# A quarter of the scratch for the descriptors of GpSimd's indirect transfers, in a graph network with a mixture of experts

## Chip, cores and metric

One core of a Trainium2 chip. The metric is the device time of one execution in microseconds; the time before is the median of 3 runs.

## What is computed

The input x is 64 graphs of 128 nodes with 128 features, with one adjacency matrix `adj` (128 x 128) for all. The reference, cut to what matters:

```python
def _slconv(x, adj, S, W):
    support = jnp.einsum('bnf,fh->bnh', x, W)
    return jnp.einsum('nm,bmh->bnh', adj * S, support)
# graph part, S = adj: 128 -> 256 -> 512 -> 128 features
h = relu(_slconv(layernorm(x), adj, adj, W1))
h = relu(_slconv(h, adj, adj, W2))
x = x + _slconv(h, adj, adj, W3)
# experts, 8 of them, the two best of each token (8192 tokens)
t = layernorm(x)
probs = softmax(t @ router_w.T)
rw, re = top_k(probs, 2);  rw = rw / max(rw.sum(-1), 1e-12)
out = t
for e in range(8):
    out = out + combine[:, e:e+1] * (gelu(t @ w1[e] + b1[e]) @ w2[e] + b2[e])
return x + out
```

## The kernel before, in words

The engines are programmed by hand, each with its own list of instructions in a fixed order, and wait for each other by semaphores. The tokens are worked on in 16 groups of 4 graphs (512 tokens).

*Graph part and routing.* For each group TensorE computes the three graph layers; ScalarE and VectorE take the products out of the PSUM. GpSimd computes the scales of both layer norms (`first_scales`, `second_scales`: L498, L500, L506, L509), the power for the gates (`power`, L528) and the residual (`residual`, L517). VectorE picks each token's two experts and finds its place among the tokens with the same pair of experts (28 pairs); the last step of that is `dest` at L739. Then GpSimd writes the group's rows to their places in the DRAM tensor `sorted_rows`: `place_rows`, four indirect scatters of 128 rows of 1040 bytes, one for each graph, two groups behind the graph layers. This is done for the first 15 groups.

*Block stage.* The sorted tokens are worked on in 87 blocks of 128, each with one pair of experts. SyncE loads a block's rows and its first weights (`load_block`, up to 24 blocks of rows and 8 of weights ahead). TensorE turns the block, multiplies it with the first matrices (L1111), ScalarE applies gelu (L958), TensorE multiplies with the second (L1124), and VectorE weighs and adds: `block_sum` at L821, `block_out` at L826. GpSimd then writes the 128 rows of `block_out` to their tokens' places in the output: `store_block`, an indirect store. There are 24 buffers of `block_rows` and of `block_out`; a store gives both back. The 16th group is not sorted; it goes through all 8 experts densely, in pieces that stand between the blocks (one expert every 9 blocks, TensorE L1146 and L1151, VectorE L720).

GpSimd's two kinds of indirect transfer, all of which use the scratch of which the change speaks (60 and 87 transfers):

```python
# place_rows(group): L535 to L540
for b in range(B):
    nc.gpsimd.indirect_dma_start(
        out=sorted_rows,
        out_offset=bass.IndirectOffsetOnAxis(ap=dest[group % 2][:, b:b + 1], axis=0),
        in_=rows[r][:, b, :], in_offset=None,
    ).then_inc(rows_placed[r], DONE)
# store_block(j): L544 to L549
pool.wait_ge(block_done, j + 1)
nc.gpsimd.indirect_dma_start(
    out=out, out_offset=bass.IndirectOffsetOnAxis(
        ap=block_rows[r][:, ID_AT:ID_AT + 1].bitcast(u32), axis=0),
    in_=block_out[r][:], in_offset=None, bounds_check=TOKENS - 1, oob_is_err=False,
).then_inc(block_stored[r], DONE)
```

GpSimd's order at the passage from groups to blocks is: the scatters of group 13, `second_scales(15)`, store 0, `power(14)`, store 1, the four scatters of group 14, store 2, `power(15)`, and then the stores 3 to 86 one after the other. GpSimd runs in order: what stands behind a transfer waits until GpSimd has issued it, though not until it has landed. At the end SyncE waits for the last store of each of the 24 buffers (L449).

The scratch is made by the object that holds the program: bytes reserved at address 0 of each SBUF partition, 16384 unless another size is given. The tensors of the kernel lie behind it.

## Time and profile before

| | |
|---|---|
| median of 3 runs | 418.77 us (418.62 to 419.15) |
| the profiled execution | 417.74 us |
| its span, first to last instruction | 416.0 us |
| mean granted clock of TensorE | 0.987 |
| TensorE busy | 380.1 us |
| GpSimd busy | 235.9 us, of which 85.3 in indirect stores and 58.8 in indirect scatters |

The rows come from the profiled execution. PE is TensorE, PEld its weight loads, DVE VectorE, ACT ScalarE, POOL GpSimd, SP SyncE; a q behind the name is the engine's queue. A line L545 is line 545 of the kernel. The span is shorter than the execution's own time by what lies around the first and the last instruction. A DMA's busy time on POOL is the time in which GpSimd issues it; the landing is counted from the start of the issue.

### The profile page before, as it was taken

The numbers are of one execution on the slowest core, as the hardware profiler recorded it, in microseconds if no ns is written. First come the engines' busy times: TensorE is split into PE (matmuls) and PEld (weight loads), VectorE is DVE, ScalarE is ACT, GpSimd is POOL, SyncE is SP. The second block draws the span as 40 slices with busy tenths as digits, with TensorE's granted clock in tenths as the row PEclk, the third lists the DMA queues.
The fourth block names the chain that finished last, engine by engine and source line by source line (L and its number), as shares of the span: only waits on it lengthen the run. The fifth ranks groups of instructions, "written<-read, shape, count | busy, mean of one in ns | idle before, by whom it ended". The sixth has DMA issues, their size and how long they took to land.

```text
span 416.0 us, 9343 instructions
## 1 busy us (share of the span) xinstructions
PE 380.1 (91%) x2771; PEld 346.3 (83%) x2771; DVE 243.9 (59%) x1114; ACT 213.4 (51%) x511; POOL 235.9 (57%) x332
## 2 busy tenths in 40 slices
PE   5599999999999999999999999979789799999970
PEld 5488989989989989989989988868678599999970
DVE  2615277577577577567577557699445455566550
ACT  2245545545545545545544544455356466676650
POOL 5171246465565465465465453566767457677671
PEclk9999999999999999999999999999999999999996
DMA  6029002022022022022021011686898789888810
GB/s 211 2 72 341 27 26 78 14 65 78 20 59 78 14 65 77 14 65 78 14 64 53 13 41 51 186 250 193 262 306 235 209 251 266 239 225 240 225 27 0
DMA packets 42799, 49.24 MB, mean 118 GB/s; under 512 B 6865, under 2 KB 37266, under 8 KB 42747
## 3 DMA queue, kind: packets, MB, share of 16 engines
q1 hardware_dynamic: 35070, 34.84, 30.6%
q0 software_dynamic: 5664, 11.94, 8.0%
q10 hardware_dynamic: 2016, 1.86, 1.3%
q8 instruction: 23, 0.38, 0.4%
q14 instruction: 26, 0.21, 0.2%
HBM read 32.53 MB, written 17.85 MB: 121 GB/s over the span
## 4 chain that ended last, share of the span: by engine, by line
PE 79%; DVE 5%; SPq 5%; issue 3%; ACTq 2%; DMA 2%; POOL 1%; ACT 1%; POOLq 0%; DVEq 0%
PE chain_ps L1061 13%; PE pair_ps L1013 8%; PE pair_ps L1014 7%; PE pair_ps L1015 7%; PE pair_ps L1041 7%; PE pair_ps L1124 6%; PE h_ps L1111 6%; PE ax_ps L1022 3%; PE route_ps L1082 3%; PE h_ps L1031 3%; PE h_ps L1033 2%; PE h_ps L1032 2%; PE ax_ps L1102 2%; PE pair_ps L1120 2%; PE turn_ps L1074 1%
## 5 line engine op out<-in xcount | busy, mean ns | idle before, releaser
L545 POOL DMA_INDIRECT out_dram<-block_out,block_rows x87 | 85.3, 981 | 37.4 <-DVE block_out L826 19.3
L536 POOL DMA_INDIRECT sorted_rows<-rows,dest x60 | 58.8, 980 | 67.3 <-DVE dest L739 53.6
L934 ACT ACTIVATE h_t<-pair_ps 128x512 f32<-128x512 f32 x64 | 38.3, 598 | 86.8 <-PE pair_ps L1015 84.8
L1061 PE MATMUL chain_ps<-w_sb,h_t 128*128 128x128 f32 x512 | 67.5, 275 | 0.0
L1061 PEld LDWEIGHTS chain_ps<-w_sb,h_t 128*128 128x128 f32 x512 | 64.8, 191 | 2.8
L958 ACT ACTIVATE block_hid<-h_ps,block_up 128x128 f32<-128x128 f32 x174 | 54.4, 365 | 12.8 <-PE h_ps L1111 12.0
L1013 PE MATMUL pair_ps<-ah_hi,w_hi 128*128 128x512 f32 x128 | 55.4, 433 | 4.0 <-DVE a_lo L594 3.3
L821 DVE SCALAR_TENSOR_TENSOR block_sum<-pair_ps,block_rows 128x128 f32<-128x128 f32 x87 | 30.4, 350 | 45.2 <-PE pair_ps L1124 42.6
L1124 PE MATMUL pair_ps<-down_sb,block_hid 128*128 x348 | 54.5, 279 | 0.4 <-ACT block_hid L958 0.4
L1111 PE MATMUL h_ps<-block_xt,block_up 128*128 128x128 f32 x348 | 53.9, 278 | 0.0
L1014 PE MATMUL pair_ps<-ah_lo,w_hi 128*128 128x512 f32 x128 | 50.9, 397 | 0.0
L1015 PE MATMUL pair_ps<-ah_hi,w_lo 128*128 128x512 f32 x128 | 50.7, 396 | 0.0
L1124 PEld LDWEIGHTS pair_ps<-down_sb,block_hid 128*128 128x128 f32 x348 | 45.6, 191 | 2.3 <-issue 0.9
L1111 PEld LDWEIGHTS h_ps<-block_xt,block_up 128*128 128x128 f32 x348 | 45.7, 191 | 2.1 <-issue 2.0
L594 DVE TENSOR_TENSOR ax_lo<-ax_ps,ax_hi 128x512 fp32r<-128x512 f32 x16 | 11.1, 692 | 52.6 <-ACT ax_hi L919 52.6
L950 ACT ACTIVATE block_xt<-ax_ps 128x128 f32<-128x128 f32 x87 | 24.0, 276 | 32.8 <-PE ax_ps L1102 21.7
L500 POOL TENSOR_TENSOR rstd<-var,neg_half 128x4 f32<-128x4 f32 x32 | 32.9, 1027 | 2.5
L826 DVE SCALAR_TENSOR_TENSOR block_out<-pair_ps,block_rows,block_sum 128x128 f32<-128x128 f32 x87 | 30.5, 351 | 3.1
L1102 PE MATMUL ax_ps<-ident,block_rows 128*128 128x128 f32 x87 | 24.6, 282 | 8.0 <-ACT block_xt L950 5.1
L1041 PE MATMUL pair_ps<-a_t,h 128*128 128x128 f32 x256 | 31.6, 276 | 0.0
L498 POOL TENSOR_TENSOR var<-moments,eps 128x4 f32<-128x4 f32 x32 | 6.5, 204 | 43.9 <-DVE moments L583 43.9
L1013 PEld LDWEIGHTS pair_ps<-ah_hi,w_hi 128*128 128x128 f32 x128 | 24.5, 192 | 8.3 <-issue 3.4
(161 smaller groups left out, 735.6 us busy)
## 6 DMA issues: line engine op xcount, KB each, us to landing
block_rows<-sorted_rows SPq DMA_DIRECT2D x87, 130.0 KB, 3.0
block_up<-in_pair_up SPq DMA_DIRECT2D x87, 129.0 KB
x_sb<-in_x SPq DMA_DIRECT2D x16, 256.0 KB, 3.1
down_sb<-in_pair_down SPq DMA_DIRECT2D x1, 3584.0 KB, 15.1
sorted_rows<-empty_rows SPq DMA_DIRECT2D x15, 130.0 KB, 4.6
sorted_rows<-empty_rows ACTq DMA_DIRECT2D x14, 130.0 KB
out_dram<-block_out,block_rows POOLq DMA_INDIRECT x87, 3.3
sorted_rows<-rows,dest POOLq DMA_INDIRECT x60, 2.7
```

The source lines that it names most:

```text
L536: nc.gpsimd.indirect_dma_start(out=sorted_rows, out_offset=bass.IndirectOffsetOnAxis(ap=dest[group % 2][:, b:b + 1], axis=0), in_=rows[r][ ...
L545: nc.gpsimd.indirect_dma_start(out=out, out_offset=bass.IndirectOffsetOnAxis(ap=block_rows[r][:, ID_AT:ID_AT + 1].bitcast(u32), axis=0), i ...
L934: nc.scalar.activation(h2_t[:, j, :], pair_ps[j % 2][:], ACT.Relu).then_inc(h2_ready, 1)
L958: last = nc.scalar.activation(block_hid[j % 2][:, t * P:(t + 1) * P], block_hid_ps[j % 2][:, t * P:(t + 1) * P], ACT.Gelu, bias=block_up[u ...
L1013: nc.tensor.matmul(dst, w_hi, v_hi, start=start, stop=False)
L1014: nc.tensor.matmul(dst, w_hi, v_lo, start=False, stop=False)
L1015: return nc.tensor.matmul(dst, w_lo, v_hi, start=False, stop=stop)
L1041: last = nc.tensor.matmul(pair_ps[k][:, b * P:(b + 1) * P], h1[:, b, k * P:(k + 1) * P], a_t[:], start=True, stop=True)
L1061: last = nc.tensor.matmul(chain_ps[:, b * F:(b + 1) * F], h2_t[:, j, b * P:(b + 1) * P], w3_sb[:, j, :], start=(j == 0 and b == 0), stop=( ...
L1102: nc.tensor.transpose(block_xt_ps[:, 0:P], block_rows[r][:, 0:F], ident[:]).then_inc(block_turned, 1)
L1111: last = nc.tensor.matmul(block_hid_ps[j % 2][:, t * P:(t + 1) * P], block_up[u][:, t * P:(t + 1) * P], block_xt[j % 2][:], start=True, st ...
L1124: last = nc.tensor.matmul(y[:, t * F:(t + 1) * F], block_hid[j % 2][:, t * P:(t + 1) * P], down_sb[:, bass.ds(pair, 1), t * F:(t + 1) * F] ...
```

## The change

The object that holds the program is made with a scratch of 4096 bytes in each partition in place of 16384. Nothing else is changed; each engine has the same instructions in the same order (1563 rows for TensorE, 670 for VectorE, 346 for ScalarE, 206 for GpSimd, 415 for SyncE before and after).

```diff
--- before.py
+++ after.py
@@ -1265,7 +1265,7 @@
         "up": up.transpose(1, 0, 2).reshape(features, -1),
         "b1": b1.T,
     }
-    nc = bacc.Bacc("TRN2", target_bir_lowering=False, num_devices=1)
+    nc = bacc.Bacc("TRN2", target_bir_lowering=False, num_devices=1, dynamic_dma_scratch_size=4096)
     arrays, args = {}, []
     for name, a in laid_out.items():
         a = np.ascontiguousarray(a)
```

## Rows read from the trace of the kernel before

**Rows 1.** The page, busy us (share of the span) and instructions of each engine.

```profile
PE 380.1 (91%) x2771; PEld 346.3 (83%) x2771; DVE 243.9 (59%) x1114; ACT 213.4 (51%) x511; POOL 235.9 (57%) x332
```

**Rows 2.** The page, the chain that ended last, share of the span by engine.

```profile
PE 79%; DVE 5%; SPq 5%; issue 3%; ACTq 2%; DMA 2%; POOL 1%; ACT 1%; POOLq 0%; DVEq 0%
```

**Rows 3.** Windows: us, busy us and instructions of each engine; PEclk, DMA share, GB/s.

```profile
285.00:325.00 40.00, 33.40 (x249) 29.04 (x249) 22.65 (x85) 19.92 (x68) 27.50 (x28) 1.00 0.87 257
325.00:392.00 67.00, 65.01 (x525) 59.74 (x526) 37.83 (x112) 44.27 (x146) 44.43 (x46) 1.00 0.84 236
...
408.00:416.00 8.00, 0.00 (x0) 0.00 (x0) 0.00 (x0) 0.00 (x0) 0.00 (x0) 0.52 0.00 0
```

**Rows 4.** Chain that ended last, 402 us to the end: start us, us, what.

```profile
402.77 0.72 PE pair_ps L1124 x4
...
403.90 0.36 DVE block_out L826
...
406.96 0.98 POOL out_dram L545
```

**Rows 5.** Both kinds of transfer: ns min/median/max, starts; landings of the stores.

```profile
L545 POOL DMA_INDIRECT out_dram<-block_out,block_rows x87: 975/978/1117, 273.9 to 407.0; - x87
...
L536 POOL DMA_INDIRECT sorted_rows<-rows,dest x60: 956/961/1198, 64.5 to 284.0; - x60
...
DMA to landing us min/median/max: 2.7/3.3/5.0
```

**Rows 6.** The stores up to 362 us, and those from 363 us on.

```profile
L545 POOL DMA_INDIRECT out_dram<-block_out,block_rows x53: 975/978/1117, 273.9 to 360.7; - x53
...
L545 POOL DMA_INDIRECT out_dram<-block_out,block_rows x34: 975/978/986, 362.4 to 407.0; - x34
```

**Rows 7.** GpSimd in order of time, 358 to 370 us: start, us, what [idle before].

```profile
360.68 0.98 POOL L545 DMA_INDIRECT out_dram<-block_out,block_rows  x1 [0.31 <-DVE block_out L826]
362.45 0.99 POOL L545 DMA_INDIRECT out_dram<-block_out,block_rows  x1 [0.79 <-DVE block_out L826]
...
366.59 0.98 POOL L545 DMA_INDIRECT out_dram<-block_out,block_rows  x1 [0.59 <-issue]
```

**Rows 8.** VectorE in order of time, the block_out of these two stores.

```profile
359.97 0.35 DVE L826 SCALAR_TENSOR_TENSOR block_out<-pair_ps,block_rows,block_sum 128x128 f32<-128x128 f32 x1
...
365.45 0.35 DVE L826 SCALAR_TENSOR_TENSOR block_out<-pair_ps,block_rows,block_sum 128x128 f32<-128x128 f32 x1
```

**Rows 9.** GpSimd from its last long wait on; 12 stores follow the first row.

```profile
391.57 0.97 POOL L545 DMA_INDIRECT out_dram<-block_out,block_rows  x1 [1.29 <-DVE block_out L826]
...
399.27 0.98 POOL L545 DMA_INDIRECT out_dram<-block_out,block_rows  x1 [0.30 <-DVE block_out L826]
...
405.68 0.98 POOL L545 DMA_INDIRECT out_dram<-block_out,block_rows  x1 [0.30 <-issue]
```

**Rows 10.** VectorE, two blocks one after the other near the end.

```profile
399.73 0.35 DVE L826 SCALAR_TENSOR_TENSOR block_out<-pair_ps,block_rows,block_sum 128x128 f32<-128x128 f32 x1
...
400.84 0.35 DVE L826 SCALAR_TENSOR_TENSOR block_out<-pair_ps,block_rows,block_sum 128x128 f32<-128x128 f32 x1
```

**Rows 11.** GpSimd around the scatters of group 7.

```profile
177.95 0.96 POOL L536 DMA_INDIRECT sorted_rows<-rows,dest  x1 [0.30 <-issue]
179.72 0.19 POOL L498 TENSOR_TENSOR var<-moments,eps 128x4 f32<-128x4 f32 x1 [0.80 <-DVE moments L583]
```

**Rows 12.** GpSimd's power behind the first store, and its first reader on VectorE.

```profile
274.95 1.07 POOL L528 TENSOR_TENSOR second<-euler,gap 128x4 f32<-128x4 f32 x1
...
277.91 0.15 DVE L665 TENSOR_TENSOR tops<-top_first,second 128x8 f32<-128x8 f32 x1
```

**Rows 13.** GpSimd's stores at 317 and 325 us.

```profile
317.52 0.98 POOL L545 DMA_INDIRECT out_dram<-block_out,block_rows  x1 [0.30 <-issue]
...
325.58 0.98 POOL L545 DMA_INDIRECT out_dram<-block_out,block_rows  x1 [1.81 <-DVE block_out L826]
```

**Rows 14.** Landings of the stores after 392 us.

```profile
DMA to landing us min/median/max: 3.2/3.4/3.6
```

## Prediction

> **What bounds the kernel now.** I read the page first, from the shares of the engines to the chain that ended last. TensorE is busy for 380.1 of 416.0 us [rows 1] and carries 79% of the chain [rows 2]; GpSimd, the only engine whose instructions use the scratch, is on 1% of it. Then I read the windows of the block stage: between 325 and 392 us TensorE is busy for 65.0 of 67 us; from 285 to 325 us it is busy for 33.4 of 40 while the DMA engines are at 0.87 [rows 3]. In the stretch after 392 us the chain of waits is read in order of time: TensorE until 403.5 us, two VectorE operations until 404.3, and then GpSimd alone, with the last indirect stores, until 407.9 [rows 4]. Behind that lie about 8 us in which no engine works (408 to 416 us, [rows 3]), the last landing and the waits of SyncE and the block's end.
>
> So a delay on GpSimd can cost time in two ways only: it makes TensorE or VectorE wait somewhere, or it moves the last store. GpSimd issues 60 indirect scatters and 87 indirect stores, 147 transfers, each some 0.96 to 0.98 us long [rows 5]. Back to back they come every 1.28 us: 0.98 and an idle 0.30 [rows 9]. Since TensorE finishes a block in about 1.11 us where nothing else is put between blocks (VectorE's block_out at 399.73 and at 400.84, [rows 10]), GpSimd falls behind in such runs and catches up where the last group's dense work comes between them. From 392 us to the end it never catches up: its last store starts at 406.96, although that block's result was there at 403.90 + 0.35 = 404.25 us. The normal distance between that end and a store on an idle GpSimd is 0.79 us (365.45 + 0.35 = 365.80 against a start at 366.59, [rows 7, 8]), so GpSimd is 1.9 us late at the end. **The last dozen stores are the one place where GpSimd's time is the kernel's time.**
>
> **What a smaller scratch can change.** No instruction is added, removed or moved, on any engine. The scratch holds the descriptors of transfers under way. Two things follow: tensors in the SBUF lie 12,288 bytes lower, and the scratch is used up four times as often.
>
> *Addresses.* The move is the same for all tensors and keeps every distance between them. I cost it at nothing: no row shows a duration that depends on an address. The 87 stores, from 24 pairs of buffers at different offsets, take 975 ns at the least and 978 in the median [rows 5]. Bounds: 0 in both directions within what the runs scatter, 418.62 to 419.15 us.
>
> *Use of the scratch.* At 4096 bytes can it be too small for what is under way? A transfer lands in 5.0 us at most, 3.3 in the median [rows 5]; at a spacing of 1.28 us that is four at once. How many fit into the present scratch is to be read from the trace, if filling it leaves a mark. It does, I think, once. I went through all 87 stores and compared each start with the end of its own block_out on VectorE and with the end of the GpSimd instruction before it. Each one is explained by 0.79 us behind the first or 0.30 behind the second, or follows a wait of another kind in the first few blocks. One is not: the store at 362.45 us. Its data was ready at 359.97 + 0.35 = 360.32 [rows 8], GpSimd was free at 360.68 + 0.98 = 361.66 [rows 7], so it should have started at 361.96. It came 0.49 us late, and it is also the longest of the 34 that are left, 986 ns where the median is 978 [rows 6]. By count it is store 54 (53 lie before it, [rows 6]), and with the 60 scatters transfer 114 of 147. My reading: 113 transfers fill 16384 bytes, and at the 114th GpSimd stops to take back what has finished. That is 145 bytes of a partition for each transfer. After this stop none of the remaining 33 shows another, so one stop frees the whole scratch, or nearly.
>
> The Trainium skill, "DMA: Bandwidth & Descriptors", sections on terms and on the descriptor swizzle, says that a descriptor is 16 bytes and that a transfer to 128 partitions takes 9 read and 9 write descriptors on each DMA engine; its section "SWDGE vs HWDGE vs iDMA" puts them in rings in the SBUF. If a ring has one partition's bytes, 1024 / 9 is 113 whole transfers, which is what the trace shows, and 256 / 9 is 28.
>
> With a quarter of the scratch, 113 / 4 gives a stop about every 28 transfers: at the 29th, 57th, 85th, 113th and 141st. Five stops, where there was one. Cost of each on GpSimd: 0.49 us (the row above). What covers them:
>
> - *29th*, first scatter of group 7, at 174.09 us. The four scatters end at 178.91 and GpSimd then idles 0.80 us, waiting for VectorE [rows 11]. Covered.
> - *57th*, the first store, at 273.9. Behind it stands the power, 274.95 to 276.02, which VectorE needs at 277.91 [rows 12]: 1.89 us to spare. Covered; without that cover it would delay the last scattered rows, and TensorE.
> - *85th*, at 317.52. GpSimd is behind by then, and waits for VectorE for 1.81 us before the store at 325.58 [rows 13]. Covered.
> - *113th*, at 360.68: it replaces the present stop at the 114th. Either is made up before 366.59, where GpSimd waits for VectorE again [rows 7]. Difference zero.
> - *141st*, at 399.27, in the last run, which has no idle time above 0.30 [rows 9]. Not covered: **the last store moves from 406.96 to 407.45, and the end with it, +0.49 us.** Nothing is queued behind these stores but the end of the program.
>
> The block_out and block_rows buffers that a store gives back are 24 deep, some 27 us even at 1.11 us a block; half a microsecond late is no wait there.
>
> Sum against the profiled execution: 417.74 + 0.49 = 418.2 us. That execution lies 1.0 us under the median of the runs shown, 418.77, so in terms of the median I forecast 418.77 + 0.49 = 419.26, **419.2 us**, +0.1%. Bounds of a stop: below, 0.49 / 4 = 0.12 us if its time goes by the transfers that are taken back (28 in place of 113); above, 2.1 us as in the first rival. A measurement of this kernel can tell about 0.2%, 0.84 us, from no change, so the forecast is no change that can be told.
>
> **Rivals.**
>
> 1. *The stop waits for a landing (slower).* If GpSimd can go on only when the newest transfer has landed, the price is the landing time less the spacing. The landings after 392 us have a median of 3.4 us [rows 14], so 3.4 - 1.28 = 2.1 us at the 141st, the end at 416.0 + 2.1, the median 420.9. For it: a small scratch would make such waits frequent, and this mechanism decides as soon as one stop falls among the last 12 stores. Against it: the stop in the trace ended 362.45 - 360.68 = 1.77 us after the newest transfer started, less than the shortest landing, 2.7 us [rows 5]. A wait for the second newest (3.05 us before) is not excluded; its price in the last run would be 3.4 - 2 x 1.28 = 0.8 us, still beside the bound of 0.2%. The Trainium skill, "DMA: Bandwidth & Descriptors", section "Anatomy of one DMA", gives about 2.0 us from start to completion, most of it the receipt of the write; by that estimate the wait for the newest would be 2.0 - 1.28 = 0.7 us. Chance of this rival, for the newest: 0.08.
> 2. *Each transfer pays once the small scratch has been filled (slower).* 0.49 us on all of the about 84 stores from 285 us on makes the spacing 1.77 us and GpSimd the bound: 84 x 1.77 = 149 us in place of 121.7, 27 us more, 446 us. Against it: 33 transfers after the 114th without a stop. Chance 0.02.
> 3. *No stop in the last run, or a small one (same).* The change may not do what I take it to do (the scratch may not be what the 0.49 us is from), the stops may be shifted so that the last falls before 391.57, where the idle 1.29 us before the store [rows 9] takes up the whole stop, or a stop costs 0.12 us. For it: if transfers under way stay in the scratch at a stop, the spacing is some 26 and not 28, and the last stop could move to about the 135th. The time is then 418.8. Chance 0.30.
> 4. *Something with the addresses or the order of transfers makes it faster.* Nothing in the rows speaks for it, beyond that TensorE waits for rows from 285 to 325 us, where a chance shift of stores against loads at a DMA share of 0.87 can move its waits either way by a few tenths: 418.0. Chance 0.05.
>
> The forecast's own mechanism, one uncovered stop of about half a microsecond, has 0.55.
>
> **How the numbers follow.** Forecast 0.55 at 419.2, rival 3 0.30 at 418.8, rival 1 0.08 at 420.9, rival 4 0.05 at 418.0, rival 2 0.02. The runs before lie within 0.5 us of each other (418.62 to 419.15), and I allow as much to either side of a case for another set of runs. From below, 418.8 - 0.5 = 418.3 takes in rival 3 and leaves out rival 4; above, 419.2 + 0.8 for a wait in place of a stop, and scatter, gives 420.4 and leaves out rivals 1 and 2. Slower by over 0.2% (above 419.6): rivals 1 and 2, 0.10, and a seventh of the forecast's own case, 0.08, so 0.18. Faster by over 0.2% (below 417.9): 0.05. Within 0.2%: 0.77.
>
> **What would show it.** In the profile of the changed kernel the 147 transfers keep their 0.96 to 0.98 us. The idle time before the 29th, 57th, 85th, 113th and 141st (one or two to either side, if transfers under way stay in the scratch) is 0.49 us longer than VectorE and the 0.30 us explain; the one at the 114th is gone. The last store starts about 3.2 us behind the end of its block_out where it was 2.7. TensorE's busy time and its waits before 392 us stay as they are. It is wrong if stops of 1 us or more appear, if they stand at each transfer, if there is none at the 29th, or if the end moves by over 0.8 us while the stores' spacing is as before.

## The result

With 4096 bytes of scratch the kernel takes 414.25 us (median of 4 runs, 413.51 to 415.99) against 418.96 us before (4 runs); the ratio is 0.9885, 95% interval 0.9857 to 0.9912. It is faster by 4.8 us or 1.15%, where I had forecast 419.2 us and no change. The profiled execution took 415.99 us with a span of 414.3.

The page and the windows of the changed kernel, in the columns of [rows 1 to 3]:

```profile
PE 383.1 (92%) x2771; PEld 349.3 (84%) x2771; DVE 243.9 (59%) x1114; ACT 213.7 (52%) x511; POOL 236.3 (57%) x332
...
PE 81%; DVE 5%; SPq 5%; issue 3%; ACTq 1%; POOL 1%; ACT 1%; DMA 1%; POOLq 0%; DVEq 0%
```

```profile
285.00:325.00 40.00, 33.03 (x241) 28.80 (x240) 21.35 (x81) 19.75 (x66) 27.06 (x28) 0.96 0.84 241
325.00:392.00 67.00, 63.92 (x503) 58.58 (x502) 36.78 (x109) 42.76 (x140) 43.06 (x45) 0.97 0.84 237
```

Nothing here has become shorter. The block stage is even behind: in each of the two windows the granted clock of TensorE fell once from 2.4 to 1.2 GHz (0.96 and 0.97 in the mean, 1.00 in [rows 3]). The change doesn't bring this each time: a second trace of the changed kernel (`s4096_again` below) has it in one window only, and its last store starts at 407.95 us. The last two pieces of the chain, and VectorE's last block_out:

```profile
409.29 1.28 POOLq L93
...
410.87 0.98 POOL out_dram L545
```

```profile
407.78 0.35 DVE L826 SCALAR_TENSOR_TENSOR block_out<-pair_ps,block_rows,block_sum 128x128 f32<-128x128 f32 x1
```

The last store starts 3.9 us later than before (410.87 against 406.96, [rows 4]) and yet the span is 1.7 us shorter. So the gain lies behind the last store. There stands an instruction that I had not looked for: the drain with which GpSimd closes the block of all engines. (A drain is an instruction put behind an engine's work to see it finished.) It has line L93, in the list of the queue's instructions: how many, duration in ns, start in us. Before:

```profile
L93 POOLq DRAIN  x1: 10952/10952/10952, 404.8 to 404.8; - x1
```

After:

```profile
L93 POOLq DRAIN  x1: 5302/5302/5302, 408.7 to 408.7; - x1
```

Its record starts two stores ahead of the last one, when it enters the queue, so its end is what is to be read: 404.8 + 10.95 = 415.8 us before, 7.8 us behind the last store's end at 407.94; 408.7 + 5.30 = 414.0 after, 2.2 us behind 411.85. **5.6 to 5.7 us less.** SyncE's own list of waits says the same from the other side. SyncE had seen every store land and stood at the block's end, before the change from 409.9 us on. Its arrival there and its wait:

```profile
L93 SPq DRAIN  x1: 7/7/7, 409.9 to 409.9; - x1
...
SPq L93 <- PEq L93: 6.1, 1, 6.1
```

After:

```profile
SPq L93 <- PEq L93: 0.4, 1, 0.4
```

(TensorE's queue is named since it stands in the same wait for GpSimd.) Before, all data was in DRAM 6.1 us ahead of the end, and everything waited for this drain.

The stops that I had forecast are partly there. The first scatter of group 7, transfer 29, started 0.59 us later behind VectorE's result than those of the groups beside it (1.41 us against 0.82). Here is that scatter, and behind it GpSimd's next instruction of another kind:

```profile
175.23 1.04 POOL L536 DMA_INDIRECT sorted_rows<-rows,dest  x1 [4.14 <-issue]
...
180.27 0.19 POOL L498 TENSOR_TENSOR var<-moments,eps 128x4 f32<-128x4 f32 x1 [0.20 <-DVE moments L583]
```

The idle 0.80 us behind the four scatters of [rows 11] is down to 0.20: the stop was covered. There was another of 0.57 us at transfer 49, and smaller ones of about 0.2 us in the block stage at transfers 81, 91, 116 and 126, each time where GpSimd had been idle or nearly so. At the 57th, 85th and 113th, which I had named, there was none, nor at the 141st, as far as a stop shows. In the last run of stores there is none: the last store starts 410.87 - (407.78 + 0.35) = 2.74 us behind its block_out, where it was 2.71.

### The profile page after: what moved, and what is told of

Read it like the earlier page. It is cut to its first block, busy times and chain, and to the rows that moved or that the text cites. A ratio compares the mean times of both kernels' runs of the same rounds, so it can differ in the third digit from the quotient of the medians.

```text
span 414.3 us, 9343 instructions
## 1 busy us (share of the span) xinstructions
PE 383.1 (92%) x2771; PEld 349.3 (84%) x2771; DVE 243.9 (59%) x1114; ACT 213.7 (52%) x511; POOL 236.3 (57%) x332
## 4 chain that ended last, share of the span: by engine, by line
PE 81%; DVE 5%; SPq 5%; issue 3%; ACTq 1%; POOL 1%; ACT 1%; DMA 1%; POOLq 0%; DVEq 0%
PE chain_ps L1061 13%; PE pair_ps L1013 8%; PE pair_ps L1015 7%; PE pair_ps L1014 7%; PE pair_ps L1041 7%; PE pair_ps L1124 7%; PE h_ps L1111 7%; PE ax_ps L1022 3%; PE route_ps L1082 3%; PE h_ps L1031 3%; PE ax_ps L1102 2%; PE h_ps L1033 2%; PE h_ps L1032 2%; PE pair_ps L1120 2%; PE turn_ps L1074 1%
## 5 line engine op out<-in xcount | busy, mean ns | idle before, releaser
L1124 PE MATMUL pair_ps<-down_sb,block_hid 128*128 x348 | 55.4, 283 | 0.2 <-ACT block_hid L958 0.2
L1111 PE MATMUL h_ps<-block_xt,block_up 128*128 128x128 f32 x348 | 55.4, 283 | 0.0
L1111 PEld LDWEIGHTS h_ps<-block_xt,block_up 128*128 128x128 f32 x348 | 47.2, 197 | 2.2 <-issue 2.0
L1124 PEld LDWEIGHTS pair_ps<-down_sb,block_hid 128*128 128x128 f32 x348 | 46.8, 195 | 2.1 <-issue 0.6
```

Source lines behind the costliest of these rows:

```text
L1111: last = nc.tensor.matmul(block_hid_ps[j % 2][:, t * P:(t + 1) * P], block_up[u][:, t * P:(t + 1) * P], block_xt[j % 2][:], start=True, st ...
L1124: last = nc.tensor.matmul(y[:, t * F:(t + 1) * F], block_hid[j % 2][:, t * P:(t + 1) * P], down_sb[:, bass.ds(pair, 1), t * F:(t + 1) * F] ...
```

## The experiments

"Behind the last store" is, in all that follows, the end of the closing drain less the end of the last store.

### Other sizes of the scratch

```diff
-    nc = bacc.Bacc("TRN2", target_bir_lowering=False, num_devices=1, dynamic_dma_scratch_size=4096)
+    nc = bacc.Bacc("TRN2", target_bir_lowering=False, num_devices=1, dynamic_dma_scratch_size=12288)
```

and likewise with 8192 and 2048. A, B and C are theories of what the drain's time goes by. Expected:

> The time went behind the last store: GpSimd's closing drain ends 7.83 us behind the last store's end with 16384 bytes and 2.17 us with 4096. Theory A (the drain goes through the transfers issued since the last stop that freed the whole scratch: 34 of them at 16384, 7 at 4096; 0.70 us + 0.21 us each): 12288 bytes hold 85 transfers, one stop at the 86th, 62 left at the end, drain 13.7 us behind the last store, the kernel some 6 us slower than before. Theory B (the drain's cost goes by the size of the scratch, 0.28 us + 0.46 us per 1024 bytes, because it looks through it all or because it is kept nearly full): 5.8 us behind the last store, the kernel 2 us faster than before. Theory C (the drain has nothing to do with the scratch, the difference was chance): 7.8 or 2.2.

> Theory A: 56 transfers fit, stops at the 57th and 113th, 35 left, drain 8.0 us behind the last store, time as before. Theory B: 4.1 us, 3.7 us faster than before. Theory C: 7.8 or 2.2.

> Theory A: 14 transfers fit, 7 left at the end as with 4096, drain 2.2 us behind the last store. Theory B: 1.2 us, or the landing of the last store where that is later (about 1.1 us behind its end). A price of stops: if each stop cost 0.49 us on GpSimd, two or three of the last 12 stores would stop and the last store would start 1.0 to 1.5 us later against its block_out than with 16384 bytes (2.71 us there, 2.74 with 4096).

Their closing drains, in this order:

```profile
L93 POOLq DRAIN  x1: 10188/10188/10188, 406.0 to 406.0; - x1
```

```profile
L93 POOLq DRAIN  x1: 7458/7458/7458, 409.0 to 409.0; - x1
```

```profile
L93 POOLq DRAIN  x1: 4917/4917/4917, 407.3 to 407.3; - x1
```

With last stores that end at 409.19, 412.12 and 410.53 us, that is 7.0, 4.3 and 1.7 us behind them. Theory A (13.7 and 8.0 us at 12288 and 8192) has fallen: the last stop before the end had not emptied the scratch. Theory C has fallen too. Theory B is near at 8192, but 1.2 us too low at 12288. The times follow the drain: ratio 0.998 (0.9947 to 1.0013) at 12288, 0.9917 (0.9889 to 0.9945) at 8192 and 0.9869 (0.9808 to 0.9931) at 2048, which in microseconds is 0.8, 3.5 and 5.5 less, against drains that are 0.8, 3.5 and 6.1 shorter. The stops stood at transfer 86 with 12288 bytes (0.97 us) and at 57 and 119 with 8192 (0.64 and 0.71 us). The last store at 2048 bytes was 2.90 us behind its block_out, 0.2 more than before and not the 1.0 to 1.5 that a full stop at every 14th transfer would give.

### The price of a drain by itself

The kernel before with an extra drain on GpSimd, where it waits for VectorE anyway:

```diff
+                if s - 2 == 7:
+                    nc.gpsimd.drain()
                 if 2 <= s:
                     place_rows(s - 2)
```

> Scratch 16384 as before, with one more drain on GpSimd ahead of the scatters of group 7, when 28 transfers have been issued and all have landed over 6 us ago. It measures the drain's own price. Theory A: 28 x 0.21 = 5.9 us. Theory B as a look through the whole scratch: 7.5 us; as a cost by the transfers not taken back, some 66 ns each (5.66 us over about 85 transfers): 1.9 us. Theory C: under 0.3 us. The closing drain: by theory A the scratch is filled at the 142nd transfer and 6 are left, 2.0 us; by the others 7.8 us, or some less.

```profile
L565 POOLq DRAIN  x1: 2605/2605/2605, 171.0 to 171.0; - x1
```

2.6 us, although all 28 transfers had landed long before. So it is not a wait for landings. Neither theory had the number: 28 x 0.21 is 5.9, 28 x 0.066 is 1.9. That made theory D: a drain retires the transfers that still stand in the scratch, some 0.09 us each. The closing drain stayed at 7.8 us. Two more kernels split price and size, one with the same drain in a scratch of 4096 bytes, one with 16384 bytes and three drains. Each of the three was run once (420.42, 412.82 and 421.82 us), and only their drains and stops are read here, not their times:

> Scratch 4096 with the one more drain ahead of the scatters of group 7, when 28 transfers have been issued and nothing has yet been freed. Theory D: the same 2.6 us as with 16384 bytes, since the same 28 transfers stand there; then no stop at the 29th (the scatter starts 0.82 us behind its dest, where it was 1.41 us in the changed kernel), and the closing drain again near 2.2 us. Theory E: a quarter of 2.6 us.

> Scratch 16384, two drains one behind the other ahead of group 7 and a third ahead of group 10. Theory D: 2.6 us with 28 transfers standing, 0.17 us with none (as the drain at the start of the program), and with 12 standing 0.17 + 12 x 0.087 = 1.2 us. Theory E: all three the same. Closing drain: 119 or fewer stand behind the first, 107 behind the third, which is under the 113 that fit, so no stop and by theory D 107 x 0.087 = 9.3 us behind the last store, more than the 7.83 us of the kernel before.

The drain with 4096 bytes, and the first two and the third of the other kernel:

```profile
L565 POOLq DRAIN  x1: 2605/2605/2605, 170.6 to 170.6; - x1
```

```profile
L565 POOLq DRAIN  x1: 2603/2603/2603, 170.9 to 170.9; - x1
...
L566 POOLq DRAIN  x1: 41/41/41, 173.6 to 173.6; - x1
...
L568 POOLq DRAIN  x1: 1286/1286/1286, 218.3 to 218.3; - x1
```

The size in bytes has no part in it (theory E has fallen), and the number of transfers has: 28 cost 2.60 us, 12 cost 1.29, none 0.04. **Each costs (2.60 - 1.29) / 16 = 0.082 us, beside some 0.3 us.** Of these 0.3 us most is no part of the drain: as at the block's end, its record starts when it enters the queue, while the instruction before it still runs. These are the instructions ahead of the drain with 28 and of the one with 12:

```profile
170.97 0.20 POOL L509 TENSOR_TENSOR offset<-neg_mean,rstd 128x4 f32<-128x4 f32 x1
...
218.29 0.20 POOL L509 TENSOR_TENSOR offset<-neg_mean,rstd 128x4 f32<-128x4 f32 x1
```

From their ends the drains took 2.3 and 1.1 us, which is 0.082 us for each transfer and about 0.1 us or less beside it.

With the drain ahead of group 7 there was then nothing to free at transfer 29, and the stop of 0.59 us was gone, at 4096 bytes:

```profile
174.44 1.04 POOL L536 DMA_INDIRECT sorted_rows<-rows,dest  x1 [3.56 <-DVE dest L741]
```

The kernel with three drains ended with more transfers standing than the kernel before, and its closing drain was longer, 8.8 us behind the last store (9.3 expected, and 107 x 0.082 is 8.8). It had no stop: where GpSimd had been idle, a store started the usual 0.8 us behind the end of its block_out (L831 in this kernel), as here at 328.60 against 327.80 us. By count its scratch never held more than 107.

```profile
327.45 0.35 DVE L831 SCALAR_TENSOR_TENSOR block_out<-pair_ps,block_rows,block_sum 128x128 f32<-128x128 f32 x1
...
328.60 0.98 POOL L545 DMA_INDIRECT out_dram<-block_out,block_rows  x1 [2.29 <-DVE block_out L831]
```

### Larger than needed

> Theory D, from the runs so far: the closing drain retires one by one the transfers that still stand in the scratch, some 0.09 us each (2.61 us for 28 landed ones in the run with a drain ahead of group 7), and a full scratch is freed in pieces and so stays nearly full: about 90 stood at the end with 16384 bytes (7.83 us), 25 with 4096 (2.17 us). 32768 bytes hold all 147: no stop, the drain ends 147 x 0.088 = 13 us behind the last store and the kernel is some 5 us slower than before. Theory E (the drain goes by the size of the scratch in bytes, 0.3 us and 0.46 us per 1024): 15 us, 7 us slower. Theory F (some bound on the number of transfers below 147 applies): less than 13 us, with a stop before the end.

The closing drain was 7.8 us behind the last store, as with 16384 bytes, and the ratio to the kernel before 0.9993 (0.9974 to 1.0013). This run also moves all tensors, by 16384 bytes the other way, and leaves the drain as it was: the time stays within 0.3%, so a move of the addresses alone is worth nothing that can be told here. Theories D (13 us) and E (15 us) had the number wrong; F holds, a bound on the number of transfers. Its mark is one stop, at transfer 129:

```profile
386.31 0.98 POOL L545 DMA_INDIRECT out_dram<-block_out,block_rows  x1 [0.30 <-issue]
388.41 0.98 POOL L545 DMA_INDIRECT out_dram<-block_out,block_rows  x1 [1.12 <-DVE block_out L826]
```

GpSimd was free at 387.29, so the store was due at 387.60; it came 0.8 us late. 128 transfers had been issued by then.

How many stand at the end? By 0.082 us each and 0.1 us beside it, 7.83 us are 94 transfers with 16384 bytes, 7.0 are 84 with 12288, 4.3 are 52 with 8192 and 2.2 are 25 with 4096; with 32768 bytes it is 94 again. 113, 85, 56 and 28 fit, and 128 in the last case, so a scratch that has once been full is still filled to 73 to 99% at the end. By how much a stop empties it stays open. If it freed a quarter of the room each time (28, 21, 14 and 7 transfers), 91, 84, 49 and 28 would be left, within 3 of these counts, but the stops do not stand where they then should: with 8192 bytes every 14 from the 57th on, so at the 99th, and with 4096 bytes every 7 from the 29th on. GpSimd was idle before the 99th transfer with 8192 bytes, and it started at its usual 0.80 us behind its block_out (344.71 + 0.35); the stop was at the 119th, due at 373.28:

```profile
344.71 0.35 DVE L826 SCALAR_TENSOR_TENSOR block_out<-pair_ps,block_rows,block_sum 128x128 f32<-128x128 f32 x1
...
345.86 0.98 POOL L545 DMA_INDIRECT out_dram<-block_out,block_rows  x1 [1.24 <-DVE block_out L826]
...
373.99 0.98 POOL L545 DMA_INDIRECT out_dram<-block_out,block_rows  x1 [1.01 <-DVE block_out L826]
```

### Smaller still

> 7 transfers fit. Theory D: the closing drain is bounded by the last landing, 1.2 to 1.8 us behind the last store (1.72 with 2048 bytes). Seven transfers at 1.28 us are 9 us of room against landings of at most 5.3 us, so no stop waits for a landing; each transfer pays for one retired, 0.11 us where GpSimd has just been woken, none seen where the stores follow one another. Time 413 to 415 us, the same as with 2048 bytes. A rival: with so little room GpSimd waits for landings from 285 to 390 us, where they take up to 5 us, and stops of 1 us and more appear there; it is then slower than with 2048 bytes.

> 3 transfers fit. If GpSimd waits for a landing when nothing that stands in the scratch has landed, a store can start only when the third before it has landed: 3 x 1.28 = 3.85 us against landings of 2.7 to 5.3 us from 285 to 392 us, so stops of up to 1.5 us appear there and the spacing of stores rises above 1.28 us where landings take over 3.85 us; GpSimd falls far behind, the time is 3 to 40 us above that of 4096 bytes. If it does not wait, the closing drain is 1.2 to 1.4 us and the time that of 1024 bytes.

1024 bytes: ratio 0.9857 (0.9799 to 0.9915), closing drain 1.4 us behind the last store, extra idle times of 0.11 us and none of 1 us. The first expectation holds, the rival's stops did not come. But the drain is no longer what the end waits for. It ended at 411.7 us, and SyncE, which waits for the last landing, came to the block's end only at 412.2:

```profile
L93 SPq DRAIN  x1: 7/7/7, 412.2 to 412.2; - x1
```

With 2048, 1024 and 512 bytes alike the span ends 2.1 to 2.2 us behind the last store (8.1 before, 2.4 with 4096), so a scratch under 2048 bytes has nothing more to win there. 512 bytes: ratio 1.0035 (1.0008 to 1.0062), slower than before, although the closing drain is only 1.2 us. GpSimd's waits with 512 bytes, in total, times, longest:

```profile
POOL sorted_rows L536 <- issue: 44.6, 44, 3.7
...
POOL out_dram L545 <- issue: 23.9, 61, 2.1
```

The fourth scatter of a group now waits 2 to 3.7 us for room, every time, and the last store comes 6.8 us behind its block_out. This is my first rival, the wait for a landing, and here is the size from which it decides: three transfers of room. Here are the third and fourth scatter of one group, and the landing of the third:

```profile
130.56 0.96 POOL L536 DMA_INDIRECT sorted_rows<-rows,dest  x1 [0.31 <-issue]
...
133.60 0.96 POOL L536 DMA_INDIRECT sorted_rows<-rows,dest  x1 [2.08 <-issue]
...
DMA to landing us min/median/max: 2.5/2.5/2.5
```

The first of the group had landed by 130.7 us, the third at 133.1, and the fourth started 0.5 us behind that. It is so in all nine groups whose landings the trace has: the fourth starts 0.5 to 0.6 us behind the landing of the third and 3.0 to 4.0 us behind that of the first. So GpSimd waited there for the newest transfer, where I had expected a wait for the oldest.

### Fewer transfers standing, with the scratch as it was

All runs that shortened the closing drain had also moved every address. The next two kernels keep 16384 bytes and drain GpSimd in the block stage, the first ahead of store 19, the second ahead of stores 19 and 40:

```diff
             for j in range(3, BLOCKS):
+                if j == 19:
+                    nc.gpsimd.drain()
                 store_block(j)
```

> Scratch 16384 as before, one more drain on GpSimd ahead of store 19, where GpSimd idles and 79 transfers stand. Theory D (the closing drain retires the standing transfers, 0.30 us + 0.082 us each, and that alone is what the change saved): the added drain takes 0.3 + 79 x 0.082 = 6.8 us on GpSimd, or more by a landing under way, which the 24 buffers of block_out cover and GpSimd makes up over the next 50 blocks; 68 transfers stand at the end, no stop at the 114th, the closing drain ends 5.9 us behind the last store where it was 7.8: 1.9 us off the kernel, ratio 0.9955. If what the smaller scratch brought was something else (the addresses, the place of the descriptors), the time stays as before or grows.

> A further drain ahead of store 40, with 21 standing: 2.0 to 4 us (landings take up to 5 us there) on GpSimd, made up before the end if the blocks leave GpSimd the time. 47 stand at the end: closing drain 4.2 us behind the last store, 3.6 us less than before, ratio 0.991 to 0.993 by theory D, as with 8192 bytes. If GpSimd does not catch up, the last store is late by what is left.

The added drain of the first kernel, then the two of the second:

```profile
L575 POOLq DRAIN  x1: 7725/7725/7725, 308.6 to 308.6; - x1
```

```profile
L575 POOLq DRAIN  x2: 5567/6958/8350, 308.8 to 344.0; - x2
```

Their records, too, start before the store ahead of them is done. In the first kernel that store is:

```profile
308.87 0.98 POOL L545 DMA_INDIRECT out_dram<-block_out,block_rows  x1 [0.83 <-DVE block_out L828]
```

In the second the two are:

```profile
308.99 0.98 POOL L545 DMA_INDIRECT out_dram<-block_out,block_rows  x1 [0.92 <-DVE block_out L828]
...
344.39 0.98 POOL L545 DMA_INDIRECT out_dram<-block_out,block_rows  x1 [0.31 <-issue]
```

From the end of that store the drains took 316.33 - 309.85 = 6.5 us in the first kernel, and 7.2 and 4.2 us in the second, where I had expected 6.8 (79 transfers standing) and 2 to 4 (21 standing). The first kernel's last store was again 2.8 us behind its block_out: GpSimd had made up the delay. The closing drain ended 5.6 us behind it and the ratio is 0.9975 (0.9953 to 0.9996). In the second GpSimd did not quite catch up (3.7 us behind), the closing drain was 3.9 us, the ratio 0.9935 (0.9909 to 0.9960). With 68 and 47 transfers standing at the end, 0.082 us each is 5.6 and 3.9 us: the price holds for the closing drain too. In microseconds the kernels are 1.0 (0.2 to 2.0) and 2.7 (1.7 to 3.8) faster. Their closing drains are 2.2 and 3.9 us shorter, and the second's last store is 0.95 us later. So at 16384 bytes time is gained by lowering the number that stands, with every address where it was; for the second kernel it is what the drain and the late store add up to, for the first the gain expected from the drain, 2.2 us, lies just above the interval, and what took the rest is open.

### Which size is best

> The changed kernel again, beside the next three on one chip. Closing drain 2.2 us behind the last store; ratio to the kernel before 0.987 (5.66 us less in the drain is 1.35%, some tenths of a us may be given back in stops).

> Closing drain 1.7 us behind the last store, the last store 0.16 us later against its block_out than with 4096: in sum 0.3 us less than with 4096, which a measurement can hardly tell.

> Closing drain 1.4 us, last store 0.2 us later against its block_out than with 4096: in sum 0.5 us less than with 4096, at or under what can be told.

Ratios to the kernel before, all on one chip: 0.9885 (0.9861 to 0.9910) with 4096 bytes, 0.9862 (0.9841 to 0.9882) with 2048, 0.9886 (0.9858 to 0.9913) with 1024. The intervals overlap. Nothing was found that is measurably better than the change. The expected ratio of 0.987 for 4096 bytes lies inside its interval.

## Why the prediction was wrong

- **What was missed.** The step that failed is in the first part: "Behind that lie about 8 us in which no engine works (408 to 416 us, [rows 3]), the last landing and the waits of SyncE and the block's end." I counted these 8 us as a constant. They were the second piece of GpSimd's time on the path, a drain of 7.8 us, of which only about 1.9 us were needed for the landings (SyncE stood at the block's end from 409.9 us on, 1.9 us behind the last store's end at 407.94). With 4096 bytes the drain took 2.2 us. "The last dozen stores are the one place where GpSimd's time is the kernel's time" is false for this reason. The windows told that no engine was busy, and a drain isn't counted as busy; the chain ended with the last store and had the drain's line only in a piece of 1.28 us ahead of that store, as after the change. The list of queue instructions at L93, or SyncE's wait of 6.1 us for the block's end, would have.
- **The stop at transfer 114, and why it is there.** That filling the scratch leaves a mark, and that the mark moves with its size, was right: the first stop stands at transfer 86 with 12288 bytes, at 57 with 8192, at 29 with 4096, and at 129 with 32768, where the bound of 128 applies. With the drain ahead of group 7 it was gone at 114 and at 29. The Trainium skill, "DMA: Bandwidth & Descriptors", sections on terms and on the descriptor swizzle, has a descriptor of 16 bytes and 9 of them on each DMA engine for a transfer to 128 partitions. An estimate from this is 28 transfers in 4096 bytes, 56 in 8192 and 85 in 12288; the stops at the 29th, 57th and 86th agree. There is also a smaller mark, the 0.99 us of transfers 86, 114 and 143 at 4096 bytes and of 114 at 16384. These are the first past 3, 4 and 5 times 256 / 9, and past 1024 / 9: where by this rule the ring begins anew, which I infer. Other traces bear it out: with 2048 bytes the 0.99 us stand at 72, 86, 100, 114 and 143, and the kernel with one extra drain at 16384 bytes has them at 114 although it doesn't stop there. So the 986 ns that I took for a second sign of the stop were not one.
- **"One stop frees the whole scratch, or nearly"** was wrong, and it was the link that mattered twice. The proof that I gave, no further stop among the 33 transfers behind, was weak: a stop shows only where GpSimd has been idle or where it is long. By the closing drains of five sizes the scratch stays about three quarters full or more, with 94 transfers where 113 fit in the kernel before.
- **"+0.49 us at the 141st".** Measured: 2.74 against 2.71 us behind the block_out, +0.03. Of the five stops forecast only the one at the 29th shows; those at 49, 81, 91, 116 and 126 were not forecast. The cover worked: in spite of the stops at 29 and 49 the first store started at 274.5 and 273.5 us in the two traces with 4096 bytes, where it was 273.9.
- **Rivals.** The wait for the landing of the newest transfer is real, but at 512 bytes, not at 4096. The stop at each transfer appeared as 0.11 us at 1024 and 2048 bytes where GpSimd had been idle, a quarter of the price I gave it, and cost 0.2 us at the end. Rival 3's "no stop in the last run" is what came, and its time was wrong since it, too, took the stretch behind the last store as fixed. Rival 4 ended on the right side by luck: its 418.0 us is 3.8 us too high, and its reason, addresses or the order of transfers, is not what gave the time.
- **The sum, as it should have been.** Drain 7.83 to 2.17 us, -5.66; last store +0.03; gives -5.6 us. Measured: 418.96 x 0.0115 = 4.8 us, and 4.8 again in the second set of runs. The 0.8 us between lies inside the interval (0.9857 gives 6.0 us), and I have not found a place for it.

## What to carry to other kernels

Look at what stands behind the last instruction: a stretch in which no engine is busy can be the work of a drain, which no busy share shows and the chain here did not end with, and SyncE's wait at the block's end gives it away. GpSimd's indirect transfers cost 0.08 us each once more when they are retired; a large scratch puts that off until the end, where nothing covers it, a small one has it done in between, under other work. The least size that helps here is the one that holds all transfers in flight with some to spare: 7 were enough at a spacing of 1.28 us and landings of up to 5.6 us, 3 were not. Below 2048 bytes there was nothing left to gain, since the end then waits for the last landing.

## What the runs showed of the hardware

- A drain on GpSimd takes 0.082 us for each transfer that stands in the scratch, though it has long landed, and 0.1 us or less beside that, counted from the end of the instruction before it (28 and 12 transfers: 2.3 and 1.1 us; with none its record is 0.04 us). Closing drains with 107, 68 and 47 standing: 8.8, 5.6 and 3.9 us.
- More than 128 transfers did not stand at once with 32768 bytes, where by size 227 fit: the one stop came at the 129th, and the closing drain was the same as with 16384.
- With room for three transfers (512 bytes) the fourth started 0.5 to 0.6 us behind the landing of the third, in nine groups of nine.
- Beside DMA traffic a drain took 6.5 us in one trace and 7.2 in another with 79 transfers standing, where 79 x 0.082 is 6.5, and 4.2 us with 21, where it would be 1.7. Landings under way may be the cause; I did not separate it.
